# Dense attention over edge counts: leaky slope as a sum with a clipped branch, the addition on GpSimd, the source score as the exponential's bias

### What is the reference?

```python
def gat_conv(x, src, dst, W, a_src, a_dst, b, n_nodes):
    h = (x @ W).reshape(-1, H, C)
    s_src = jnp.sum(h * a_src[None], axis=-1)
    s_dst = jnp.sum(h * a_dst[None], axis=-1)
    e = jax.nn.leaky_relu(s_src[src] + s_dst[dst], 0.2)
    m = jax.ops.segment_max(e, dst, num_segments=n_nodes)
    w = jnp.exp(e - m[dst])
    denom = jax.ops.segment_sum(w, dst, num_segments=n_nodes)
    alpha = w / denom[dst]
    return jax.ops.segment_sum(alpha[:, :, None] * h[src], dst, num_segments=n_nodes)
...
h2 = gat_conv(h1, src, dst, W2, att_src2, att_dst2, b2, N)   # one head, 128 features
```

### Which lines change?

With a the source score, d the destination score and p the destination's peak, the exponent was max(a + (d - p), 0.2a + (0.2d - p)), the second argument from ScalarE and the maximum on VectorE. It is now a + (d - p) + relu(-0.8(a + d)): ScalarE computes the relu from row_b (which now holds d) with scale -0.8 and the bias -0.8a (`bends`), GpSimd adds row_a (d - p), and a enters as the bias of ScalarE's exponential. VectorE's power operation is gone. The semaphore `s_low` is renamed `s_bend` in the part left out.

```diff
--- before.py
+++ after.py
@@ -2260,7 +2260,7 @@
         most = sb("most", [P, 2, WB])
         row_a = sb("row_a", [P, 2, WB])
         row_b = sb("row_b", [P, 2, WB])
-        low = sb("low", [P, BUF, WB])
+        bend = sb("bend", [P, BUF, WB])
         power = sb("power", [P, BUF, WB])
         grown = sb("grown", [P, BUF, WB])
         w = sb("w", [P, BUF, WB])
...
@@ -2327,17 +2327,7 @@
                     c.link(dve.tensor_tensor(top[:, :], top[:, :], mine, ALU.add))
                     c.link(dve.scalar_tensor_tensor(peak[:, :], top[:, :], NEG_SLOPE, top[:, :], ALU.mult, ALU.max))
                     dve.tensor_tensor(shift[:, 0, :], mine, peak[:, :], ALU.subtract).then_inc(s_shift, 1)
-                    dve.scalar_tensor_tensor(shift[:, 1, :], mine, NEG_SLOPE, peak[:, :], ALU.mult, ALU.subtract)\
-                        .then_inc(s_shift, 1)
-
-                def powers(g):
-                    b, t = divmod(g, NT)
-                    dve.wait_ge(s_low, g + 1)
-                    dve.wait_ge(s_row, 2 * b + 2)
-                    if g >= BUF:
-                        dve.wait_ge(s_grown, g - BUF + 1)
-                    dve.scalar_tensor_tensor(power[:, g % BUF, :], row_a[:, b % 2, :], h[:, t, 0:1], low[:, g % BUF, :],
-                                             ALU.add, ALU.max).then_inc(s_power, 1)
+                    dve.tensor_copy(shift[:, 1, :], mine).then_inc(s_shift, 1)
 
                 def weights(g):
                     dve.wait_ge(s_grown, g + 1)
@@ -2360,7 +2350,7 @@
                 c.link(dve.tensor_reduce(ends[:, 0:1], src, AX.X, ALU.max))
                 c.link(dve.tensor_reduce(ends[:, 1:2], src, AX.X, ALU.min))
                 dve.tensor_scalar(ends[:, 1:2], ends[:, 1:2], -1.0, None, ALU.mult).then_inc(s_ends, 1)
-                dve.tensor_scalar(slow[:, :], src, NEG_SLOPE, None, ALU.mult).then_inc(s_slow, 1)
+                dve.tensor_scalar(slow[:, :], src, NEG_SLOPE - 1.0, None, ALU.mult).then_inc(s_slow, 1)
                 dve.memset(h[:, :, D + 2:D + 3], 1.0).then_inc(s_slow, 1)
                 dve.wait_ge(s_across, 1)
                 dve.tensor_reduce(far[:, :], k.psum[0:2, 4, 0:P], AX.X, ALU.max).then_inc(s_far, 1)
@@ -2379,7 +2369,6 @@
                 for b in range(B):
                     for t in range(NT):
                         g = b * NT + t
-                        powers(g)
                         if b + 1 < B:
                             for at in range(found(t - 1), found(t)):
                                 find(b + 1, at)
@@ -2455,24 +2444,25 @@
                         act.activation(row[:, b % 2, :], flat(k.psum[:, bank:bank + 2, :])[:, 0:WB], ACT.Copy)\
                             .then_inc(s_row, 1)
 
-                def lows(g):
+                def bends(g):
                     b, t = divmod(g, NT)
                     act.wait_ge(s_row, 2 * b + 2)
                     if g >= BUF:
                         act.wait_ge(s_power, g - BUF + 1)
-                    act.activation(low[:, g % BUF, :], row_b[:, b % 2, :], ACT.Identity,
-                                   bias=slow[:, t:t + 1]).then_inc(s_low, 1)
+                    act.activation(bend[:, g % BUF, :], row_b[:, b % 2, :], ACT.Relu,
+                                   bias=slow[:, t:t + 1], scale=NEG_SLOPE - 1.0).then_inc(s_bend, 1)
 
                 def grow(g):
                     act.wait_ge(s_power, g + 1)
                     if g >= BUF:
                         act.wait_ge(s_w, g - BUF + 1)
-                    act.activation(grown[:, g % BUF, :], power[:, g % BUF, :], ACT.Exp).then_inc(s_grown, 1)
+                    act.activation(grown[:, g % BUF, :], power[:, g % BUF, :], ACT.Exp,
+                                   bias=h[:, g % NT, 0:1]).then_inc(s_grown, 1)
 
                 act.wait_ge(s_slow, 1)
                 take(0)
-                lows(0)
-                lows(1)
+                bends(0)
+                bends(1)
                 for b in range(B):
                     for t in range(NT):
                         g = b * NT + t
@@ -2480,7 +2470,18 @@
                         if b + 1 < B and t == TAKE:
                             take(b + 1)
                         if g + 2 < N:
-                            lows(g + 2)
+                            bends(g + 2)
+
+            @block.gpsimd
+            def _(pool):
+                for g in range(N):
+                    b = g // NT
+                    pool.wait_ge(s_bend, g + 1)
+                    pool.wait_ge(s_row, 2 * b + 2)
+                    if g >= BUF:
+                        pool.wait_ge(s_grown, g - BUF + 1)
+                    pool.tensor_tensor(power[:, g % BUF, :], row_a[:, b % 2, :], bend[:, g % BUF, :],
+                                       ALU.add).then_inc(s_power, 1)
 
 
 def attention_network(nc, k, X, order, W, table1, adj_t):
```

More of the change, by code:

```diff
@@ L2278, in dense_attention @@
         s_in = [sem(f"s_in{q}") for q in range(LOADS)]
-        s_bias, s_ends, s_far, s_lim, s_slow, s_most, s_across, s_shift, s_rows, s_row, s_low, s_power, s_grown, s_w, \
+        s_bias, s_ends, s_far, s_lim, s_slow, s_most, s_across, s_shift, s_rows, s_row, s_bend, s_power, s_grown, s_w, \
             s_out, s_free, s_d = (sem(n) for n in (
                 "s_bias", "s_ends", "s_far", "s_lim", "s_slow", "s_most", "s_across", "s_shift", "s_rows", "s_row",
-                "s_low", "s_power", "s_grown", "s_w", "s_out", "s_free", "s_d"))
+                "s_bend", "s_power", "s_grown", "s_w", "s_out", "s_free", "s_d"))
         def found(t):
```

### What does the profiler show before the change?

One profiled execution on the slowest core, in us unless ns is written; L12 is line 12 of the kernel. 1 busy time (PEld: TensorE's weight loads), 2 busy tenths in 40 slices (PEclk: granted clock), 3 DMA queues, 4 the chain that ended last, 5 costly groups with the idle time before them and its releaser, 6 DMA issues. The chain is left out here.

```text
span 5331.9 us, 80609 instructions
## 1 busy us (share of the span) xinstructions
PE 3841.2 (72%) x20241; PEld 2389.8 (45%) x20242; DVE 3417.0 (64%) x6908; ACT 1427.5 (27%) x3278; POOL 1410.2 (26%) x1385
## 2 busy tenths in 40 slices
PE   2678888887795767679576665849999567773576
PEld 0335443333344656434465633434444345542465
DVE  8987777766555777574577766760110466667798
ACT  2530000111022333112233312320110245552355
POOL 0430000000007777000777700000000177771000
PEclk7985699998896666789667677979999767676777
DMA  0000201122146666104666605956556255552441
GB/s 5 0 0 0 112 32 69 81 102 102 54 189 185 181 184 176 18 13 198 181 183 182 173 15 169 324 186 234 191 198 246 72 167 166 165 165 51 149 121 52
DMA packets 339213, 678.59 MB, mean 127 GB/s; under 512 B 49532, under 2 KB 239997, under 8 KB 316541
## 3 DMA queue, kind: packets, MB, share of 16 engines
q1 hardware_dynamic: 275421, 498.68, 27.8%
q0 software_dynamic: 63648, 178.14, 12.1%
HBM read 509.90 MB, written 166.75 MB: 127 GB/s over the span
## 5 line engine op out<-in xcount | busy, mean ns | idle before, releaser
L1041 POOL DMA_INDIRECT g_e_got<-relation_table,g_e_idx x832 | 809.3, 973 | 723.6 <-issue 687.6
L1041 POOL DMA_INDIRECT ga_e_got<-gat_table,ga_e_idx x416 | 454.7, 1093 | 1297.2 <-ACT ga_e_idx L961 1170.7
L1727 PE MATMUL psum<-adj_hot_s,adj_hot_d 128*128 128x512 bf16 (+1 forms) x2912 | 613.6, 371 | 110.2 <-issue 89.5
L1141 PE MATMUL psum<-g_e_wtd,g_e_hot 128*128 128x136 f32 x1664 | 549.9, 433 | 93.3 <-DVE g_e_wtd L1299 92.1
L1727 PEld LDWEIGHTS psum<-adj_hot_s,adj_hot_d 128*128 128x128 bf16 x2912 | 271.6, 101 | 452.9 <-issue 144.1
L1141 PE MATMUL psum<-ga_e_wtd,ga_e_hot 128*128 128x260 f32 x832 | 381.7, 587 | 115.8 <-DVE ga_e_wtd L1299 115.5
L1703 DVE TENSOR_SCALAR adj_hot_s<-adj_wide,adj_node 128x3200 bf16<-128x3200 f16 x416 | 435.4, 1047 | 0.2 <-issue 0.2
L1141 PEld LDWEIGHTS psum<-g_e_wtd,g_e_hot 128*128 128x128 f32 x1664 | 378.5, 283 | 117.5 <-DVE g_acc L1312 52.3
L1093 PE MATMUL psum<-g_q,g_e_hot_q 128*128 x2496 | 382.1, 279 | 62.9 <-DVE g_e_prod L1180 43.5
L1982 PE MATMUL psum<-ggn_adj_buf,ggn_M 128*128 128x512 f32 (+1 forms) x1050 | 403.7, 547 | 2.5 <-PEq L645 2.5
L1093 PEld LDWEIGHTS psum<-g_q,g_e_hot_q 128*128 128x128 bf16 x2496 | 290.8, 129 | 120.3 <-issue 68.6
(11 more groups left out here) (496 smaller groups left out, 6858.9 us busy)
## 6 DMA issues: line engine op xcount, KB each, us to landing
ggn_adj_buf<-adjacency_t SPq DMA_DIRECT2D x75, 1600.0 KB, 7.0
relation_table<-g_p_out SPq DMA_DIRECT2D x50, 1024.0 KB, 3.8
adjacency<-adj_cum SPq DMA_DIRECT2D x25, 1600.0 KB, 5.2
gd_ring<-adjacency_t SPq DMA_DIRECT2D x125, 320.0 KB, 3.0
g_e_hot_q<-by_dst_gather SPq DMA_DIRECT2D x208, 128.0 KB, 3.0
g_e_hot<-by_dst_scatter SPq DMA_DIRECT2D x52, 512.0 KB, 4.3
g_e_hot_p<-by_dst_gather SPq DMA_DIRECT2D x208, 128.0 KB
nb_cum<-adjacency SPq DMA_DIRECT2D x25, 1024.0 KB, 12.6
```

Source lines behind the costliest of these rows:

```text
L1041: pool.indirect_dma_start(got[:, q, u, :], None, table[:, :], bass.IndirectOffsetOnAxis(ap=idx[:, q, u:u + 1], axis=0)).then_inc(s_got[q], 16)
L1141: pe.matmul(k.psum[:, SUM_BANK + u, 0:FW], hot[:, b, q * GRP + u, :], wtd[:, q, u, :], start=True, stop=True).then_inc(s_sum[u], 1)
L1727: last = pe.matmul(k.psum[:, b, 0:n], hot_d[:, h, u, :], hot_s[:, u % RING, at:at + n], start=False, stop=False, skip_group_check=True)
```

### What were the times without the change?

| what | value |
|---|---|
| time, median of 3 runs | 5327.35 us (5327.17 to 5328.91) |
| the profiled execution | 5333.61 us, span 5331.9 us |
| PE busy | 3841.2 us (72%) |
| DVE busy | 3417.0 us (64%) |
| ACT busy | 1427.5 us (27%) |
| POOL busy | 1410.2 us (26%), none of it in this stage |
| products of this stage (L2426) | 1250, mean 336 ns |
| rounds of this stage | 5001.0 (first product) to 5308.8 us (start of the last) |

### What happened to the run time?

Run time went up by 1.1%.

The changed kernel takes 5388.16 us (5379.99 to 5392.38) against 5327.26 us before: the ratio is 1.0112, 95% interval 1.0099 to 1.0125. It is slower, by 61 us. The profiled execution has a span of 5388.1 us against 5331.9 us, 56.2 us more.

A forecast was written before the change was run, and what follows sets the result against it. VectorE and GpSimd taking turns were to bound the dense stage: 0.65 us more a round, 65 us over 100 rounds plus 16 us over 25, less some 6 us hidden, +75 us: 5,402 us, range 5,264 to 5,425 us.

The forecast's parts named there:

- the choice between two outcomes: Second attention layer's dense stage: VectorE and GpSimd mostly take turns, 5,402 us (slower 0.70), or overlap, 5,264 us (faster 0.25).
- mostly take turns: Dense stage: VectorE's operations and GpSimd's addition, each reading two SBUF tensors, seldom run together; 0.65 us more a round.
- GpSimd's price: Dense stage: GpSimd's addition of 640 columns, estimated at 1.45 us from 1,159 ns for a product of 512 columns.
- what an addition costs VectorE: Dense stage, 125 rounds: each addition adds its full 1.45 us while about 0.8 us goes; 0.65 us more a round.
- the strongest case for the other side: Dense stage: engines overlap, TensorE or ScalarE bounds the first 100 rounds at about 1.7 us; 5,264 us; faster 0.25.
- the 2.33 us of a round with one search: Dense stage, first four of five blocks: time from search to search before the change, forecast to become 2.98 us.
- The prediction's bound of ScalarE's two passes: Dense stage: ScalarE's work of 0.82 + 0.74 = 1.55 us a round, nearly level with VectorE in the last block.

### Why was the prediction right, and where its size was off?

**The main cause.** The change moved one of VectorE's tile passes to GpSimd, where the addition reads two SBUF tensors, and VectorE's two remaining kinds of pass read two SBUF tensors each. A VectorE pass that begins while an addition runs waits for the rest of it: 68 of the 125 weight passes took 2.06 us and the other 57 their old 0.82 us. The time that VectorE is blocked in this way is more than what it was relieved of. Both sides were measured. With the addition kept on GpSimd, but VectorE's passes replaced by reductions that read one SBUF tensor, the kernel took 5274.3 us. With VectorE's passes kept, but GpSimd writing for 1.57 us a round and reading nothing, it took 5265.6 us. With both reading it took 5388.2 us, and 5327.3 us before the change.

**Its direction, and the choice between two outcomes, were right.** The prediction said that the trace before never showed such a pair side by side, took it that they mostly take turns, and forecast 5,402 us with 0.70 for slower; 5388.2 us was measured, inside its range of 5,264 to 5,425 us. That range reaches down to the outcome with no blocking at all, so by itself it says little. By the Trainium skill, page "SBUF — State Buffer", section "Who interferes with whom", a VectorE instruction with two SBUF inputs contends with a GpSimd instruction that reads SBUF and not with one that only writes it. The runs agree: the weight pass had a mean of 1490 ns beside GpSimd's addition and 826 ns beside its fill.

**A sign in the trace before was passed over.** That no pair with two SBUF tensors on both engines stood side by side there is so. But 100 of VectorE's float16 comparisons started while GpSimd's product was running, and took 1.10 us in place of 316 ns. The turns that the prediction assumed could be read there, though not for the kind of operation that this stage has.

**GpSimd's price was close.** It was estimated at 1.45 us from a GpSimd product of 512 columns in another stage; undisturbed, in the run where VectorE's passes read one SBUF tensor, it was 1.56 us. That is long beside the 0.82 us of the same addition on VectorE, but it was not what cost the time: at that length and without the blocking the kernel was faster than before by 53 us.

**The step that was mis-sized is what an addition costs VectorE.** The sum put the full 1.45 us of every addition in VectorE's way, 0.65 us more for each of the 125 rounds, 81 us together, and allowed 6 us in all for additions that pass beside other work. Measured, the stage grew by 57.5 us (first to last product, 307.8 to 365.3 us), 0.46 us a round: the first four blocks by 45.5 us and the last one, where a round went from 1.54 to 2.09 us, by 12.0 us.

Where it went can be counted in the two traces, from start to start of VectorE's instructions in the stage. The weight passes held it 85 us longer, the searches 36 us, the addition of 128 columns to a tile of counts (L2310) 12 us and the small operations 11 us: 144 us, or 1.15 us for each addition. It was idle 11 us more. The removed passes had held it for 99 us, 0.80 us each. That leaves 56 us. So of a 1.56 us addition about a quarter passes while VectorE is free or at work that is not blocked. That the forecast missed the time by 14 us and not by more is in part luck: the addition was 0.11 us longer than estimated, and with its real length the same sum would have been 14 us higher.

**The price of the strongest case for the other side came out, its working only in part.** It said that, if the engines overlapped, the first 100 rounds would take about 1.7 us each, 0.63 us less, and the kernel 5,264 us. With GpSimd reduced to writing for as long as the addition lasts it took 5265.6 us. The first four blocks fell from 269.9 to 210.9 us there, 0.59 us a round, but to 2.11 us a round and not 1.7; the 2.33 us of a round with one search, from which the forecast had started, is less than the 2.70 us that a round of these blocks takes on average. What limits a round at 2.11 us stays open. The last block took 39.5 us against 37.9 before: nothing was gained there, as the prediction had it. The condition did not hold, since the real addition has to read.

**The rest of the change was rightly left out of the sum.** With the new algebra but the addition on VectorE the kernel took 5320.2 us, ratio 0.9984 (0.9974 to 0.9993): the bias that lengthens ScalarE's exponential from 737 to 828 ns costs nothing, and the plain addition, 817 ns against 876 ns for the old operation, accounts for the 7 us gained. The prediction's bound of ScalarE's two passes, 1.55 us a round from their durations, was a little high: with 828 and 814 ns (1.64 us) the last block of that run still ran at 1.47 us a round, because consecutive passes of one engine overlap in the records by some 0.1 us each. Nor does the number of buffers matter: with five in place of three the changed kernel took 5390.5 us.

### What carries over to other kernels?

Before a pass is moved from VectorE to GpSimd, look at what the passes left on VectorE read: if they and the moved one take two tensors each from SBUF, add most of the GpSimd time (here 1.15 of 1.56 us) to VectorE's own, and not to GpSimd's alone. Here VectorE was relieved of 0.80 us a round, blocked for 1.15 and idle for 0.09 more, and the round grew by 0.46 us. A GpSimd pass that reads a single SBUF tensor was not tried.

A rise in the mean duration of instructions that were not changed, with no idle time beside it, is how such blocking looks in a profile. Compare mean durations of unchanged groups before busy shares, and look at the shortest and the longest of a group, since a mean hides that some wait for a whole GpSimd instruction and others not at all. Then test with a version in which one side does not read.

### What did the runs show of the hardware that was not expected?

- Which reads are hit. Beside GpSimd's additions a VectorE reduction from PSUM kept its 820 ns and an operation with one PSUM and one SBUF tensor its 346 ns. In the run with one SBUF tensor per pass the reductions from SBUF took 812 ns, the longest of 125 of them 821 ns. But a minimum of a float32 SBUF tensor against one value a partition has one SBUF tensor as well, and in the changed kernel three of them had a mean of 1831 ns, against 546 ns before. The three beside GpSimd's fills took 1982 ns each, though GpSimd only wrote, while two-input operations of 128 columns kept their 284 ns there. The 546 ns for 640 columns, against 812 ns for the reduction, show that this is a faster form. By the Trainium skill, page "SBUF — State Buffer", section "Who interferes with whom", such operations contend with GpSimd in their two-port modes; these rows agree.
- Who waits. In the run with one SBUF tensor per pass three such minimums met additions and took only 542 to 544 ns. Each had started 0.09 to 0.10 us before the next addition, and that addition took 1852 to 1865 ns, where most took 1530 to 1560 ns. So the time was lost on GpSimd. Beside the fills the minimum started 0.07 us before the next fill and was still the one that waited; what decides at so short a distance is left open.
- A small operation is blocked like a large one: two additions of two SBUF tensors of five columns took 1.46 us in place of 170 ns.
- The two do not quite take turns. In the last block a weight pass (0.74 us from start to start before) and an addition (1.51 us from start to start where one follows the other at once, in the run with one SBUF tensor per pass) would need 2.25 us, and the round lasts 2.09 us.
